# A 16-head attention: q and k projected feature-major, their bf16 parts stacked by DMA through DRAM, causal masks as selects after the exponential

## The edit

- In a0 and a1 the projection takes the weights as the stationary operand, so that q and k come out with features on the partitions (`project_stacked`). For a1 a second projection with permuted weights gives the partner features of the rope, and the bias is a column added in the rotation. The host hands over the weights transposed and in the needed order, and the context transposed.
- The parts are made for q and k in one operation each, unrepeated. The SyncE queue stores each part to DRAM and loads it into the rows of QS and KS that need it: 3 stores and 18 loads a batch, on the queue that also loads the experts' weights. KS starts as zeros, so the other head's rows stay zero; QS and KS have three buffers in place of two. No transposes, copies and masked copies of parts are left in a0 and a1.
- In a0 and f0 the mask matmuls of the transposed scores go; GpSimd sets the masked exponentials to zero in PT (`affine_select`), and the value matmuls wait for it. The exponent gets a bias of -50. The mask matmuls of the row scores stay.
- The batches of a0 and a1 are unrolled; the eight transposes of weights at the start go.

```diff
@@ (Layer)
+    def stacked_seq(self, half):
+        seq = [("xT", "f", "act"), ("m", "b", "dve"), ("qk", "f", "dve")] + ([("qr", "f", "dve")] if self.rope else [])
+        seq += [("o1", "d", "dve")]
...
@@ (SyncE)
+        def stack_parts(sp, L, f):
...
+            def store(k):
+                sem_k, value = made[k]
+                sp.wait_ge(sem_k, value)
+                sp.dma_start(qk_parts[f.par][k * 2 * P:(k + 1) * 2 * P].rearrange("(a f) t -> f a t", a=2),
+                             part_of[:, k].rearrange("p (a t) -> p a t", a=2)).then_inc(parts_out, 16)
+
+            def fetch(k):
+                for t in range(TERMS):
+                    if Q_TERMS[t] == k:
+                        sp.dma_start(dst_q[16 * t:16 * t + 16], qk_parts[f.par][k * 2 * P:k * 2 * P + P].rearrange(
+                            "(r g) t -> r g t", g=8)).then_inc(stacked_in[f.par], 16)
+                    if K_TERMS[t] == k:
+                        for j in range(2):
+                            lo = k * 2 * P + P + 64 * j
+                            sp.dma_start(dst_k[16 * t + 8 * j:16 * t + 8 * j + 8, :, j, :],
+                                         qk_parts[f.par][lo:lo + 64].rearrange("(r g) t -> r g t", g=8))\
+                                .then_inc(stacked_in[f.par], 16)
+
+            store(0)
+            if f.idx >= SLOTS:
+                sp.wait_ge(s["st"], f.of(8, -8 * (SLOTS - 1)))
+            for k in range(PARTS):
+                sp.wait_ge(parts_out, base + 16 * (k + 1))
+                if k + 1 < PARTS:
+                    store(k + 1)
+                fetch(k)
...
                     if n == 0:
                         load_experts(sp)
...
+                    for b in range(B):
+                        f = Batch(b // 2, b % 2)
+                        stack_parts(sp, L, f)
...
@@ (GpSimd)
+            def split_stacked(f):
+                pool.wait_ge(s["high"], f.of(1, 1))
...
+                if L.rope:
+                    pool.tensor_tensor(flat_of(rest), flat_of(qk_s), part_of[:, 0], ALU.subtract).then_inc(s["split"], 1)
+                    pool.wait_ge(s["split"], at(1))
+                else:
+                    pool.wait_ge(s["f_dve"], f.of(1, 1))
+                pool.tensor_copy(part_of[:, 1], flat_of(rest)).then_inc(s["split"], 1)
+                pool.wait_ge(s["split"], at(n - 1))
+                pool.tensor_tensor(part_of[:, 2], flat_of(rest), part_of[:, 1], ALU.subtract).then_inc(s["split"], 1)
...
+            def mask(b, p):
+                pool.wait_ge(s["exp"], b.of(8, p + 1))
+                pool.sem_inc(stands["pool"], 1)
+                diagonal = PT[p % 4][:].rearrange("p u (c t) -> p u c t", t=S)
+                if L.name == "a0":
+                    pool.affine_select(diagonal[:, :, :, 1:P], diagonal[:, :, :, 1:P], [[0, 2], [0, TPB], [1, P - 1]],
+                                       ALU.is_gt, 0.0, base=1, channel_multiplier=-1)
+                    last = pool.affine_select(diagonal[:, :, :, 0:1], diagonal[:, :, :, 0:1], [[0, 2], [-1, TPB], [0, 1]],
+                                              ALU.is_ge, 0.0, base=0, channel_multiplier=-1)
+                else:
+                    last = pool.affine_select(diagonal[:, :, :, 0:P], diagonal[:, :, :, 0:P], [[0, 2], [0, TPB], [1, P]],
+                                              ALU.is_ge, 0.0, base=0, channel_multiplier=-1)
+                last.then_inc(masked, 1)
...
@@ (ScalarE)
+            def high_stacked(f):
...
+                if not (L.name == "a0" and f.first()):
+                    act.wait_ge(parts_out, 16 * PARTS * (earlier(L) + f.idx))
+                act.activation(part_of[:, 0], src, ACT.Copy).then_inc(s["high"], 1)
...
@@ (VectorE)
+            def split_first(f):
...
+                dve.tensor_tensor(flat_of(rest), bank[:], part_of[:, 0], ALU.subtract).then_inc(s["f_dve"], 1)
+
+            def rotate_stacked(f):
...
+                for k, (name, to) in enumerate((("qk", qk_s), ("qr", qk_t))):
+                    bank = item(f, name)
+                    for a in range(2):
+                        col = 2 * k + a
+                        last = dve.scalar_tensor_tensor(flat_of(to)[:, a * S:(a + 1) * S], bank[:, a * S:(a + 1) * S],
+                                                        bias_cols[:, col:col + 1], turn_t[:, k, :], ALU.add, ALU.mult)
+                    last.then_inc(s["f_dve"], 1)
...
@@ (TensorE)
+            def project_stacked(at):
...
+                for k, name in enumerate(("qk", "qr") if L.rope else ("qk",)):
...
+                    for a in range(2):
+                        weight = w_T[:, 8 + a if k else first + a, :]
+                        last = pe.matmul(bank[:, a * S:(a + 1) * S], weight, xcT[f.par][:, a * S:(a + 1) * S],
                                          start=True, stop=True)
+                    last.then_inc(s["f_ready"], 1)
...
@@ (row_scores)
-                    if n in (0, len(L.maxima) // 2):
+                    if n == 0 and L.stacked:
+                        pe.wait_ge(stacked_in[m.par], 16 * STACK_LOADS * (earlier(L) // 2 + m.half + 1))
+                    if n in (0, len(L.maxima) // 2) and not L.stacked:
...
@@ (scores)
                     if L.causal:
-                        pe.matmul(bank[:, 0:P], ident_b, masks[:, 3 + mask_of(L, 0), :], start=False, stop=True)
-                        pe.matmul(bank[:, S:S + P], KS[b.par][:, h, P:S], rhs[:, P:S], start=True, stop=False)
-                        last = pe.matmul(bank[:, S:S + P], ident_b, masks[:, 3 + mask_of(L, 1), :],
-                                         start=False, stop=True)
+                        last = pe.matmul(bank[:, S:S + P], KS[L.slot(b)][:, h, P:S], rhs[:, P:S], start=True, stop=True)
...
@@ (values)
-                pe.wait_ge(s["exp"], b.of(8, 2 * q + 2))
+                if L.causal:
+                    pe.wait_ge(masked, Batch(b.half + (B // 2 if L.rope else 0), b.par).of(8, 2 * q + 2))
+                else:
+                    pe.wait_ge(s["exp"], b.of(8, 2 * q + 2))
```

More of the change, by code:

```diff
@@ L37 @@
 MROW = 96
+SLOTS = 3
+SPLITS = {"a0": 2, "a1": 3}
+Q_TERMS = (0, 0, 0, 1, 1, 2)
+K_TERMS = (0, 1, 2, 0, 1, 0)
+STACK_LOADS = 3 * TERMS
 CAPACITY = 640
@@ L71, in __init__, with turned_seq @@
         self.quad = self.groups // 2
+        self.stacked = ctx
+        self.seq = self.stacked_seq(half) if ctx else self.turned_seq(half)
+        self.bank = {n: t % NW for t, (n, _, _) in enumerate(self.seq)}
+        self.part = {n: p for n, p, _ in self.seq}
+        self.who = {n: e for n, _, e in self.seq}
+        self.cols = 384 if causal else 512
+    def stacked_seq(self, half):
+        seq = [("xT", "f", "act"), ("m", "b", "dve"), ("qk", "f", "dve")] + ([("qr", "f", "dve")] if self.rope else [])
+        seq += [("o1", "d", "dve")]
+        seq += [(f"S{n}", "w", "dve") for n in range(half // 2)]
+        seq += [("o2", "d", "act")]
+        seq += [(f"S{n}", "w", "dve") for n in range(half // 2, half)]
+        seq += [("o3", "d", "dve"), ("v", "w", "act")]
+        seq += [(f"S{n}", "w", "dve") for n in range(half, 2 * half)]
+        return seq
+    def turned_seq(self, half):
+        ctx, rope = self.ctx, self.rope
         seq = [("xT", "f", "act"), ("Q0", "w", "dve")] + ([] if ctx else [("cT", "f", "act")])
@@ L78, in __init__, with slot @@
         seq += [(f"S{n}", "w", "dve") for n in range(half, 2 * half)]
[L79 to L84, removed]
+        return seq
+    def slot(self, x):
+        return x.idx % SLOTS if self.stacked else x.par
     def filled(self, name):
@@ L172, in peeled @@
         step(x)
+    if unrolled:
+        for b in range(-3, B + 1):
+            peeled(b)
+        return
     for b in range(-3, 1):
@@ L377, in program @@
         ksel_set = sem("ksel_set")
-        wT_made = sem("wT_made")
-        wT_copied = sem("wT_copied")
+        parts_out = sem("parts_out")
+        stacked_in = [sem(f"stacked_in{p}") for p in range(2)]
         N_SMALL = 14
@@ L508, in _ @@
                             first_context(sp, L, par)
[L509 to L514, removed]
+                    for b in range(B):
+                        f = Batch(b // 2, b % 2)
+                        stack_parts(sp, L, f)
+                        if n == 0 and f.first():
+                            sp.wait_ge(ksel_set, 1)
+                            for T in KS[1:SLOTS]:
+                                sp.dma_start(T[MROW:P], KS[0][MROW:P]).then_inc(ksel_set, 16)
+                        if 1 <= b < B - 1:
+                            sp.wait_ge(s["w_ready"], f.previous().of(L.fills("w"), L.filled("v")))
+                            sp.dma_start(xcT[1 - f.par][:, S:2 * S], ctx_in[b + 1]).then_inc(s[f"ctx{1 - f.par}"], 16)
             queues_sp(sp)
@@ L568, in split, with masks_of @@
                                        ALU.subtract).then_inc(s["split"], 1)
+            def mask(b, p):
[11 more added lines that the diff above has]
```

(77 more changed lines are left out.)

184 lines of the change are left out of this document (122 added, 62 removed).

## What the kernel has to compute

```python
x = x + L0_xattn(layernorm(x), ctx, ctx)    # "a0": 16 heads of 8, causal
x = x + L0_ffn(layernorm(x))                # "f0": 16 heads of 4, causal, rope; then 8 experts, top 2
x = x + L1_xattn(layernorm(x), ctx, ctx)    # "a1": 16 heads of 8, rope, biases, no mask
x = x + L1_ffn(layernorm(x))                # 8 experts, top 2, with a capacity

def L0_xattn(q, k, v):
    qh, kh, vh = heads(q @ Wq.T), heads(k @ Wk.T), heads(v @ Wv.T + bv)
    scores = einsum('bhsd,bhtd->bhst', qh, kh) / sqrt(8)
    mask = triu(ones((256, 256), bool), k=0).at[0, 0].set(False)
    probs = softmax(where(mask, -inf, scores))
    return join(einsum('bhst,bhtd->bhsd', probs, vh)) @ Wo.T + bo

def L1_xattn(q, k, v):
    q, k = rope(heads(q @ Wq.T + bq)), rope(heads(k @ Wk.T + bk))   # q * cos + rotate_half(q) * sin
    return join(softmax(q @ k.T / sqrt(8)) @ heads(v @ Wv.T + bv)) @ Wo.T + bo
```

## The kernel as it stood

| | |
|---|---|
| time, median of 3 | 923.71 us |
| profiled execution | 922.18 us, span 920.4 us |
| busy in the span | TensorE 684.3 us, VectorE 532.4, ScalarE 379.4, GpSimd 304.5 |
| 60 to 120 us (a0) | TensorE 59.35 us, VectorE 45.41, ScalarE 36.65, GpSimd 13.36 |
| 300 to 330 us (f0) | TensorE 28.70 us, VectorE 23.22, ScalarE 15.76, GpSimd 6.52 |
| 670 to 700 us (a1) | TensorE 27.35 us, VectorE 25.16, ScalarE 17.65, GpSimd 6.12 |
| operations in a0, mean | GpSimd 128x256 subtraction 0.67 us, 128x512 cast 0.61; VectorE copy to QS 0.68, masked copy to KS 0.74 |
| f0, 260 to 340 us | 68 matmuls of L1485, 16 of which make a batch |
| first row score (L1454) | starts at 33.4 us |
| DMA, first 60 us | 10.64 MB; engines over 80% busy from 18 to about 42 us |

### Profiler output for the unedited kernel

The page is one execution under the profiler, slowest core; times in us unless marked ns, Lnnn a source line. Parts: engine busy times, 40 slices in busy tenths (PEclk is TensorE's granted clock), DMA queues, the critical chain, the costliest instruction groups (busy, mean ns, idle before and its releaser), DMA issues.

```text
span 920.4 us, 18337 instructions
## 1 busy us (share of the span) xinstructions
PE 684.3 (74%) x6329; PEld 488.0 (53%) x6330; DVE 532.4 (58%) x1425; ACT 379.4 (41%) x658; POOL 304.5 (33%) x405
## 2 busy tenths in 40 slices
PE   2599999856999998545777813788988875189970
PEld 2478787734777776342344412456655545167650
DVE  4777766625778876464333341888888735701113
ACT  2266565522465555312333401276666551033320
POOL 2422211004223310223777612232232001367772
PEclk9999999975899999756999965699999995589995
DMA  6800000000000000010111252000000001021115
GB/s 193 263 13 9 6 0 1 1 1 1 1 2 2 0 2 1 12 35 21 48 50 47 42 141 65 7 6 8 6 0 1 2 1 46 13 47 43 46 47 149
DMA packets 36306, 31.77 MB, mean 35 GB/s; under 512 B 4775, under 2 KB 30714, under 8 KB 36244
## 3 DMA queue, kind: packets, MB, share of 16 engines
q1 hardware_dynamic: 31124, 21.48, 8.1%
q0 software_dynamic: 5120, 9.46, 4.0%
HBM read 21.48 MB, written 10.49 MB: 35 GB/s over the span
## 4 chain that ended last, share of the span: by engine, by line
PE 53%; DVE 20%; issue 10%; DMA 7%; POOL 4%; ACT 4%; SPq 1%; DVEq 0%; POOLq 0%; ACTq 0%
PE OT L1508 7%; DVE row_max L990 7%; PE W L1454 6%; PE ST L1485 4%; PE W L1436 4%; PE ST L1732 3%; PE W L1457 2%; PE W L1402 2%; PE ST L1688 2%; PE OT L1743 2%; PE W L1743 2%; PE ST L1489 1%; DMA PT<-token_rows,in_from 1%; PE ST L1488 1%; PE ST L1487 1%
## 5 line engine op out<-in xcount | busy, mean ns | idle before, releaser
L990 DVE TENSOR_REDUCE row_max<-W 128x4 f32<-128x512 f32 (+1 forms) x320 | 205.3, 683 | 74.5 <-PE W L1457 55.7
L761 ACT ACTIVATE PT<-ST 128x768 f32<-128x768 f32 (+1 forms) x192 | 161.9, 879 | 82.2 <-PE ST L1489 56.8
L1454 PE MATMUL W<-KS,QS 96*128 96x256 bf16 (+1 forms) x768 | 134.6, 269 | 25.2 <-DVE KS L982 8.1
L1454 PEld LDWEIGHTS W<-KS,QS 96*128 96x128 bf16 x768 | 72.9, 102 | 64.9 <-issue 15.7
L1485 PE MATMUL ST<-QS,KS 128*128 128x256 bf16 x384 | 101.2, 276 | 2.6 <-DVE QS L1009 2.0
L1508 PE MATMUL OT<-PT,VA 128*32 128x256 f32 (+1 forms) x1536 | 89.1, 350 | 1.0 <-ACT PT L761 1.0
L1457 PE MATMUL W<-const_b 128*128 128x128 bf16 x512 | 85.8, 229 | 0.0
L547 POOL TENSOR_TENSOR qk_s<-qk_s,qk_t 128x256 f32<-128x256 f32 (+1 forms) x16 | 15.9, 995 | 184.2 <-DVE qk_t L955 184.2
L1436 PE MATMUL W<-const_b,parts 128*96 128x128 bf16 x640 | 57.4, 237 | 12.9 <-POOL parts L567 9.0
L531 POOL TENSOR_TENSOR rstd<-var_eps,half_neg 128x2 f32<-128x2 f32 x24 | 16.9, 705 | 141.6 <-DVE var_eps L917 141.6
L751 ACT ACTIVATE KS<-W,hmask 96x1024 bf16<-96x1024 bf16 (+1 forms) x64 | 53.0, 891 | 20.0 <-PE W L1436 19.7
(11 more groups left out here) (222 smaller groups left out, 1421.1 us busy)
## 6 DMA issues: line engine op xcount, KB each, us to landing
w_sb<-block_out SPq DMA_DIRECT2D x16, 256.0 KB, 4.5
ctx<-in_ctx SPq DMA_DIRECT2D x16, 128.0 KB, 2.1
w_sb<-in_L_ffn_w SPq DMA_DIRECT2D x2, 1024.0 KB, 7.3
cf_sb<-in_L_ffn_c_fc SPq DMA_DIRECT2D x1, 2048.0 KB, 15.4
token_rows<-tokens SPq DMA_DIRECT2D x8, 256.0 KB, 2.3
block_out<-zero_row SPq DMA_DIRECT2D x1, 2048.0 KB, 9.1
out<-X SPq DMA_DIRECT2D x4, 256.0 KB, 2.4
const_f<-const_c SPq DMA_DIRECT2D x1, 720.5 KB, 8.6
```

Source lines behind the costliest of these rows:

```text
L761: act.activation(PT[p % 4][:, :, 0:L.cols], ST[p % 2][:, :, 0:L.cols], ACT.Exp, scale=L.scale).then_inc(s["exp"], 1)
L990: dve.tensor_reduce(row_max[:, i, h:h + k], bank[:, 0:k * t].rearrange("p (h t) -> p h t", t=t), AX.X, ALU.max).then_inc(s["w_dve"], 1)
L1454: last = pe.matmul(bank[:, j * t:(j + 1) * t], QS[m.par][0:MROW, h // L.per_group, i * P:(i + 1) * P], KS[m.par][0:MROW, h, 0:t], start=Tr ...
```

## On the chip

The edit cost 2.3% of the run time.

The changed kernel takes 943.92 us, the median of 4 runs (939.01 to 947.75). The kernel before, measured beside it, takes 923.41 us (922.43 to 924.73). The ratio is 1.023 with a 95% interval of 1.020 to 1.026.

The account below looks back on a forecast made before the run. TensorE was taken to set the pace in the first attention, with the DMA chain fitting inside a batch. 923.7 - 31 - 12 - 24 + 16 = 873; with some waits for selects 877 us, range 852 to 908.

Parts of the forecast that it names:

- The late start: At the start, loads queue behind the experts' weights; first row scores at about 53 us, not 33.4: +16 us net.
- That fits in a batch of 15.5 us: DMA path in a batch: 21 issues 9.5 us plus landings near 2 us, about 13 us from high part to last load.
- The rival named, 1 us an issue: 21 issues and two landings (25 us) set the step of both attentions: +76 us, about 1,000 us in all; slower 0.06.
- a0 at 15.5 us a batch, -31 us: First attention: TensorE sets the pace, 4.6 us leave it, batch falls from 19.4 to 15.5 us; -31 us over eight.
- f0, -12 us for the dropped mask matmuls: Second attention loses only its masks, about 1.5 us of 18.8 a batch: -12 us.
- The time of a select: GpSimd gets eight selects, estimated at 0.7 to 1.3 us each, and comes to 9 to 13 us a batch.
- a1, -24 us: Third attention: copies and turning go, second projection adds 1.1 us; batch falls from 21.5 to some 18.5 us, -24 us.
- a step of 25 us in place of 19.4 and 21.5: Slower case: 21 issues and two landings set the step of both attentions at 25 us, +76 us there.

## Looking back

### Why the prediction was wrong

The forecast was 877 us (852 to 908), faster with 0.92. The kernel got slower, 943.92 us against 923.41. a0, f0 and a1 are the three attentions in the order in which they run, and a step is the time of one batch. **The main cause of the slower kernel is the order on the one DMA queue of SyncE, in two places.** The loads of the experts' weights stand ahead of the first stores, and the context of the next batch stands behind the 21 stores and loads of a batch. With the weights moved behind a0 the changed kernel took 926.49 us, with the context moved ahead 918.37 us, and with both 898.49 us. So these two orders cost 45.4 us; without them the change brings about 25 us.

The forecast had priced the first order and not the second, but that is the smaller part of its miss. With the context moved ahead and the weights left where they are, which is the kernel that its sum describes, the time is still 41 us above 877. The savings were forecast too large: with both orders mended the three attentions gave back 10.0, 3.7 and 12.4 us, 26.1 in all, where the sum had 31, 12 and 24, so 67.

- **The late start: right.** Forecast was a first row score at about 53 us in place of 33.4 us, as the first stores wait behind weights that keep the DMA engines busy until about 42 us, at a net price of 16 us. Measured: 53.4 us, and 17.4 us of time given back when the weights were moved.
- **"That fits in a batch of 15.5 us": this step failed.** The chain of 3 stores and 18 loads was forecast at 13 us from the high part to the last load, and was 14.0 us from the first store to the end of the last issue, plus a landing near 2 us; the issues were forecast at 9.5 us and by their medians add up to 11.6. That the chain is shorter than a step would have been enough only if nothing of the next batch stood behind it. The context load does, and the projection waits for it. Its turn in a0: context issued at 125.34 us, projection at 127.58, high part at 128.72, first store at 129.34, last load's issue done at 143.32, next context at 143.37. That is a loop of 18.0 us; in a1, with the second projection and the rotation in it, 23.1 us. The code of the changed kernel shows it (the load stands behind `stack_parts`, in a buffer that the batch before still uses); the forecast priced the queue and left out what else is on it. With a third context buffer and the load ahead, the step of a1 fell from 22.4 to 24.6 us to 19.5 us. The forecast had 18.5 us for it.
- **The clock inside that loop.** The forecast has no term for it. In a1 TensorE stands idle for 1.6 to 2.7 us in each turn behind the first until the context lands; behind the wait of 1.59 us its granted clock was 0.50 (1.2 GHz), and the eight projection matmuls took 3.4 us, where they took 1.8 at the full clock with the context ahead. With the weights moved, one turn of the same loop ran at a granted clock of 1.00 and took 21.3 us, and the two behind it 22.1 and 23.5. The loop's own length thus eats a1's saving (a step before was 21.5 us), and the clock makes it a loss. The loss varies: in the profiles of three kernels with this loop a1 took 168.4, 173.4 and 176.4 us.
- **The rival named, 1 us an issue, was not the way.** Issues took 0.44 us for QS, 0.65 us for KS and 0.38 us for a store, and their number stayed the same in the kernel that was 25.5 us faster. The rate of the queue bounds a step only from 14.8 us on (in a0, with both orders mended, from the first store to the end of the next context's issue). The trace puts the context's issue at 143.37 us, 0.05 us behind the last load and the waits ahead of it. "DMA engines do not wait on semaphores", says the Trainium skill, in "DMA: Bandwidth & Descriptors", section "Anatomy of one DMA — SWDGE (gpsimd) path": a wait happens on the sequencer that issues, before dispatch. The trace agrees, here for DMAs issued by SyncE.
- **a0 at 15.5 us a batch, -31 us: this step failed as well, and it is the largest term.** The forecast took 4.6 us of TensorE's work from a step of 19.4 us, as TensorE was busy 59.35 of 60 us. The work did go: from 90 to 130 us TensorE was busy 33.58 of 40 us in place of 39.55, about 15.3 us in a step of 18.2, an estimate from these two. But the step didn't follow it. With the context loop cut the step was 18.2 us, and without selects as well 17.1 us. So 4.6 us of work gave back 2.3 us at most. The step is a chain over TensorE, VectorE, ScalarE and GpSimd that the matmuls had only filled; taking matmuls out leaves the chain. Besides, the first step of a0 took 23.9 us with the loop, against 18.2 before and 18.5 with both orders mended. The Trainium skill, in "Trainium Kernel Development and Optimization", section "Performance Expectations", calls matmul busy time a bad metric for how close a kernel is to roofline, as matmuls are pipelined, and the weight loads' busy share one of the good ones. The trace agrees that the two differ: in those 60 us of the kernel before, matmuls were busy 59.35 us and weight loads 48.20.
- **f0, -12 us for the dropped mask matmuls: wrong in size.** It fell by 2.5 us. Without the selects, it fell by another 8.0 us (5.4 to 9.4 against the six profiles of f0 with its selects). The time of a select was forecast well enough (0.7 to 1.3 us; 0.64 us for the large and 0.20 for the small one), but it was only counted as GpSimd's work. At the end of a step the value matmuls wait for exponential and selects: about 1 us a batch (19.1 us a step with selects, 18.2 without) went from TensorE to this wait. The step before was 19.3 to 19.4 us by the turned maxima, and not 18.8, which came from a count of matmul records.
- **a1, -24 us:** it came out at +8.1 us because of the loop and the clock in it. With the context ahead, the seven distances between its turned maxima (the matmuls that turn a batch's row maxima) sum to 134.4 us, against 148.7 us before and 157.0 us in the changed kernel: the mechanism was there, 14.3 us over seven steps, about two thirds of the 21 us that 3 us a step would be.

One sum of the forecast is off by little: a step of 25 us in place of 19.4 and 21.5 would add 73 us over both attentions, not 76.

Not settled: how the 17.1 us of a0's step without selects divide up; how much of the 45.4 us is the clock, as the loop ran at the full clock in single turns alone; and why both edits together bring 2.5 us more than the sum of the two, which lies within the spread of the runs (the kernel with the weights moved has runs from 922.55 to 929.52 us).

### What to carry to other kernels

When work is moved to a DMA queue, list everything else on that queue and ask of each entry what waits for it: a load for the next round that stands behind this round's chain closes a loop, and then the step is the chain's latency plus the path back, however short the chain is beside the step. At the start, ask what bulk loads stand ahead. An engine that is busy nearly all of a stretch doesn't mean that taking work from it shortens the step by that work: look for the chain through the other engines, and count an operation that is moved off the busy engine, but into that chain, with its latency.

### What the runs showed of the hardware

- TensorE's granted clock fell to 0.50, the level of 1.2 GHz, behind a wait of 1.6 us for the context in a1 (681 to 684 us of the changed kernel), and the eight projection matmuls took 3.4 us in place of 1.8. It did so behind most of these waits and not all: behind one of 1.84 us, with the weights moved, it stayed at 1.00. With the context issued earlier it was 1.00 from 620 to 720 us.
- The cost of issuing a load on SyncE didn't follow its bytes: 0.65 us for 32 KB into 8 partitions of KS, 0.44 us for 64 KB into 16 partitions of QS, 0.38 us for a store of 128 KB from 128 partitions. Twelve KS loads are 7.8 of the 14.0 us of a batch's chain. A store landed in 1.8 us in the median, and the first one, behind the experts' weights, in 14.8 us.
- A select (`affine_select`, float32, in place) of 4 elements a partition takes 0.20 us on GpSimd, one of 508 elements 0.64 us; a0 pays both for each pair of heads.
- The exponential of 128x768 elements took 0.81 us before and 0.90 us with the bias from a tile (medians of a0 and f0); no run tried the bias alone.
